# The fourth head's bias moves from TensorE to VectorE in a fused transformer block

### What does this kernel compute?

```python
h = _layernorm(x, axis=-1) * (1 + ca) + sa
# attention: xn is a second layer norm, of h
tok_attn = jnp.einsum('bqhd,bkhd->bhqk', tok_q, tok_k)
attn = (tok_attn + pos_attn[None]) / scale
rel = jnp.arange(S)[None, :] - jnp.arange(S)[:, None] + MAX_LEN
bias = bias_table[rel]
attn = attn + jnp.transpose(bias, (2, 0, 1))[None]
attn = jax.nn.softmax(attn, axis=-1)
out = jnp.einsum('bhqk,bkhd->bqhd', attn, tok_v)
...
x = x + ga * attention(h)
h = _layernorm(x, axis=-1) * (1 + cb) + sb
x = x + gb * ffn(h)      # fp4_linear(gate), fp4_linear(up), silu, fp4_linear(down)
```

### Which lines change?

The bias of head 3 is kept in fp32 with that of the other heads, and PE's identity products are gone. PSUM's four banks are reordered (SLOT), so that heads 0 and 3 are neighbours, and heads 1 and 2. DVE adds the bias of heads 0 and 3 in one instruction over two banks, after both score products. ACT takes their exponential in one instruction, and copies heads 1 and 2 in one; GpSimd adds their bias in one. The subtraction that makes the low halves of the transposed tokens goes from DVE to GpSimd. The centring of the layer norms of batches 2 to 7 goes from DVE (subtract and multiply) to ACT (scale and bias), for which DVE makes the bias -mean x rstd.

```diff
-        H32 = tabs[:, 0:2 * NG * BIASED * TOEP].bitcast(F32).rearrange("p (h x) -> p h x", h=NG * BIASED)
-        HHL = tabs[:, 2 * NG * BIASED * TOEP:].rearrange("p (s g x) -> p s g x", s=2, g=NG)
+        H32 = tabs.bitcast(F32).rearrange("p (h x) -> p h x", h=H)
...
-            return PT[:, kt, 1:3, :] if kt < 2 else PM[:, kt - 2, :, :]
+            return PT[:, kt, 2:4, :] if kt < 2 else PM[:, kt - 2, :, :]
+
+        SLOT = (0, 2, 3, 1)
+
+        def outer(table):
+            return table[:, 0:HG:HG - 1, :]
...
@@ GpSimd
+            def rstd(n, centred=None):
 
                 pool.wait_ge(ln_mv, n + 1)
                 settled(pool)
                 nc.gpsimd.tensor_scalar(ve[:, :], mv[:, :, 1], EPS, None, ALU.add).then_inc(ln_ve, 1)
+                if centred:
+                    pool.wait_ge(*centred)
                 pool.wait_ge(ln_ve, n + 1)
                 nc.gpsimd.tensor_tensor(rs[:, :], ve[:, :], half[:, :], ALU.pow).then_inc(ln_rs, 1)
...
+            def x_low(kc, idx):
+
+                pool.wait_ge(misc_free, idx + 1)
+                nc.gpsimd.tensor_tensor(XnT[:, 1, kc, :], XF[kc], XnT[:, 0, kc, :], ALU.subtract).then_inc(xt_low, 1)
+
+            def add_bias(b, u):
 
                 g, kt = divmod(u, QT)
                 n = b * UNITS + u
                 y0 = P * kt
-                for j in heads:
-                    pool.wait_ge(st_copied, 2 * n + j)
-                    p = middle(kt)[:, j - 1, :]
-                    nc.gpsimd.tensor_tensor(p, p, H32[:, BIASED * g + j, y0:y0 + S][:, ::-1], ALU.add).then_inc(biased_pool, 1)
+                pool.wait_ge(st_copied, n + 1)
+                p = middle(kt)
+                nc.gpsimd.tensor_tensor(p, p, H32[:, HG * g + 1:HG * g + 3, y0:y0 + S][:, :, ::-1], ALU.add)\
+                    .then_inc(biased_pool, 1)
...
-                    add_bias(nb, v, (1,))
+                    add_bias(nb, v)
                 for what, k, g, idx in uses(b, u - 1, last):
                     if what == "m":
                         m_low(k, g, idx)
-                if not late(nb, v):
-                    add_bias(nb, v, (2,))
+                if u == 4 and not last:
+                    for kc in range(KC):
+                        x_low(kc, misc(b, f"xT{kc}"))
                 for what, k, g, idx in uses(b, u - 1, last):
                     if what == "p":
                         qk_low(k, g, idx)
                 if prep:
-                    if u in (5, 16):
-                        rstd(2 * (b + 2) + (u == 16))
+                    if u == 5:
+                        rstd(2 * (b + 2), (ln_xn, QT * (b + 2)))
+                    if u == 16:
+                        rstd(2 * (b + 2) + 1, (ln_xhat, QT * (b + 3)))
...
@@ ACT
-                for j in (1, 2):
-                    nc.scalar.activation(middle(u % QT)[:, j - 1, :], psT[:, j, :], ACT.Copy).then_inc(st_copied, 1)
-
-            def attend(b, u, last):
+                nc.scalar.activation(middle(u % QT), psT[:, 2:4, :], ACT.Copy).then_inc(st_copied, 1)
+
+            def centre_in(src, n, cols, done):
+
+                act.wait_ge(ln_nm, n + 1)
+                for t in cols:
+                    nc.scalar.activation(Xn[:, t, :], src[:, t, :], ACT.Identity, scale=rs[:, t:t + 1],
+                                         bias=nm[:, t:t + 1]).then_inc(done, 1)
+
+            def attend(b, u, last, prep=False):
                 nb, v, n = unit(b, u)
                 act.wait_ge(biased_dve, n + 1)
-                exp_biased(PT[:, v % 2, 0, :], exp_dve)
-                act.wait_ge(st_pe, n + 1)
-                nc.scalar.activation(PT[:, v % 2, 3, :], psT[:, 3, :], ACT.Exp).then_inc(exp_pe, 1)
+                exp_biased(PT[:, v % 2, 0:2, :], exp_dve)
                 if not last or not late(b, u + 1):
                     copy_pool(*unit(b, u + 1)[0:2])
                 if late(nb, v):
-                    act.wait_ge(biased_late, 2 * (v - LATE) + 2)
+                    act.wait_ge(biased_late, v - LATE + 1)
                 else:
-                    act.wait_ge(biased_pool, 2 * n + 2)
+                    act.wait_ge(biased_pool, n + 1)
                 exp_biased(middle(v % QT), exp_pool)
...
+                if prep and u in (6, 7):
+                    if u == 6:
+                        act.wait_ge(misc_ready, misc(b, "xT1") + 1)
+                    centre_in(X, 2 * b, ALL[2 * (u - 6):][:2], ln_xhat)
+                if prep and u == 17:
+                    centre_in(Xn, 2 * b + 1, ALL, ln_xn)
...
@@ DVE
-                nc.vector.tensor_tensor(PT[:, u % 2, 0, :], psT[:, 0, :], H32[:, BIASED * g, y0:y0 + S][:, ::-1], ALU.add)\
+                nc.vector.tensor_tensor(PT[:, u % 2, 0:2, :], psT[:, 0:2, :],
+                                        outer(H32[:, HG * g:HG * (g + 1), y0:y0 + S])[:, :, ::-1], ALU.add)\
                     .then_inc(biased_dve, 1)
...
-                    nc.vector.tensor_tensor(middle(kt)[:, j - 1, :], psT[:, j, :], H32[:, BIASED * g + j, y0:y0 + S][:, ::-1], ALU.add)\
-                        .then_inc(biased_late, 1)
+                nc.vector.tensor_tensor(middle(kt), psT[:, 2:4, :], H32[:, HG * g + 1:HG * g + 3, y0:y0 + S][:, :, ::-1],
+                                        ALU.add).then_inc(biased_late, 1)
...
-            def x_low(kc, idx):
-
-                dve.wait_ge(misc_free, idx + 1)
-                nc.vector.tensor_tensor(XnT[:, 1, kc, :], XF[kc], XnT[:, 0, kc, :], ALU.subtract).then_inc(xt_low, 1)
-
+            def shift_of(b, second, centred):
+
+                n = 2 * (b + 2) + second
+                dve.wait_ge(ln_rs, n + 1)
+                dve.wait_ge(*centred)
+                nc.vector.scalar_tensor_tensor(out=nm[:, :], in0=mv[:, :, 0], scalar=-1.0, in1=rs[:, :], op0=ALU.mult,
+                                               op1=ALU.mult).then_inc(ln_nm, 1)
...
+                if prep and u == 6:
+                    shift_of(b, 0, (ln_xn, QT * (b + 2)))
                 if prep and u == 17:
-                    norm2(b + 2, ALL[:2])
+                    shift_of(b, 1, (ln_xhat, QT * (b + 3)))
                 maxima(kb, kg, tiles[2:3])
-                if not last and u in (3, 4):
-                    x_low(u - 3, misc(b, f"xT{u - 3}"))
                 if prep:
                     if u in (3, 4):
                         norm1_stats(b + 2, ALL[2 * (u - 3):][:2])
-                    if u in (6, 7):
-                        norm1(b + 2, misc(b, "xT1"), ALL[2 * (u - 6):][:2])
                     if u in (12, 15):
                         norm2_stats(b + 2, ALL[2 * (u == 15):][:2])
-                    if u == 17:
-                        norm2(b + 2, ALL[2:])
                 maxima(kb, kg, tiles[3:4])
...
@@ PE
-                n, h, bank = b * UNITS + u, HG * g + j, psT[:, j, :]
+                n, h, bank = b * UNITS + u, HG * g + j, psT[:, SLOT[j], :]
                 if kt == 0 and j == (0 if late(b, u - 1) else 1):
                     pe.wait_ge(m_loaded, 32 * (b * NG + g + 1))
                 if not isinstance(n, int) or n >= 1:
                     if j in (1, 2) and late(b, u - 1):
-                        pe.wait_ge(biased_late, 2 * (u - 1 - LATE) + j)
+                        pe.wait_ge(biased_late, u - LATE)
                     elif j in (1, 2):
-                        pe.wait_ge(st_copied, 2 * n - 2 + j)
+                        pe.wait_ge(st_copied, n)
                     else:
-                        pe.wait_ge(exp_pe if j else biased_dve, n)
-                if j == HG - 1:
-                    y0 = P * kt
-                    for part in range(2):
-                        nc.tensor.matmul(bank, identh[:, :], HHL[:, part, g, y0:y0 + S][:, ::-1], start=(part == 0), stop=False)
+                        pe.wait_ge(biased_dve, n)
                 return nc.tensor.matmul(bank, KS[0:ROWS_ST, h, P * kt:P * (kt + 1)], QS[0:ROWS_ST, h, :],
-                                        start=(j != HG - 1), stop=True)
+                                        start=True, stop=True)
...
-                    score_T(nb, v, 0).then_inc(st_dve, 1)
+                    score_T(nb, v, 0)
                 scores(kb, kg, tiles[0:1])
                 if not late(nb, v - 1):
-                    score_T(nb, v, 3).then_inc(st_pe, 1)
+                    score_T(nb, v, 3).then_inc(st_dve, 1)
                 scores(kb, kg, tiles[1:2])
                 if late(nb, v):
                     weigh(nb, v - 1)
                     if v + 1 < UNITS:
-                        score_T(b, u + 1, 0).then_inc(st_dve, 1)
+                        score_T(b, u + 1, 0)
+                        score_T(b, u + 1, 3).then_inc(st_dve, 1)
                         score_pool(b, u + 1)
-                        score_T(b, u + 1, 3).then_inc(st_pe, 1)
                 else:
                     score_pool(*unit(b, u + 1)[0:2])
```

More of the change, by code:

```diff
@@ L54 @@
 ROWS_ST = 114
-BIASED = HG - 1
 EPS = 1e-5
@@ L120, in adaln_block @@
         ident = sb("ident", [P, P])
```

(86 more changed lines are left out.)

### What did one profiled run look like?

How to read it: one execution, slowest core, us unless ns; L and a number is a source line. 1 busy time by engine, 2 the same in 40 slices (tenths; PEclk the granted TensorE clock), 3 DMA queues, 4 the chain that set the end, 5 groups by cost and what they waited for, 6 DMA issues and landing times. The chain is left out here.

```text
span 1090.0 us, 17981 instructions
## 1 busy us (share of the span) xinstructions
PE 871.2 (80%) x4212; PEld 367.5 (34%) x4212; DVE 893.3 (82%) x2070; ACT 620.5 (57%) x1171; POOL 755.6 (69%) x803
## 2 busy tenths in 40 slices
PE   4415879878887967977987889798878888888887
PEld 1212323322322322322332233232235555555554
DVE  3975787886986886888788698588869999999994
ACT  3331677676865865866776687586733333333332
POOL 2472567756855865866675686576268999999995
PEclk9765799898988998988889898899989999999999
DMA  8991201111211121111111111112010111112111
GB/s 274 333 198 61 77 30 67 52 61 54 72 56 48 49 83 45 53 69 54 63 54 60 55 47 57 55 57 65 16 63 25 49 58 55 60 43 67 53 39 44
DMA packets 56961, 76.89 MB, mean 71 GB/s; under 512 B 6380, under 2 KB 47988, under 8 KB 56904
## 3 DMA queue, kind: packets, MB, share of 16 engines
q1 hardware_dynamic: 51272, 63.74, 18.5%
q10 hardware_dynamic: 5632, 12.59, 3.3%
HBM read 58.08 MB, written 17.97 MB: 70 GB/s over the span
## 5 line engine op out<-in xcount | busy, mean ns | idle before, releaser
L1320 DVE CUSTOM_DVE_ANT_0 PS<-PS,arena 128x512 f32<-128x512 f32 x512 | 348.8, 701 | 104.2 <-PE PS L1694 102.6
L1694 PE MATMUL PS<-KS,QS 112*128 112x512 f16 x512 | 216.5, 426 | 129.5 <-DVE mx L1320 70.0
L672 POOL TENSOR_TENSOR PT<-PT,arena 128x512 f32<-128x512 f32 x120 | 156.5, 1317 | 80.1 <-ACT PT L1056 80.1
L1047 ACT ACTIVATE PT<-PT 128x512 f32<-128x512 f32 x192 | 148.6, 774 | 103.4 <-DVE PT L1346 103.1
L1725 PE MATMUL PS<-QS,KS 114*128 114x512 f16 x512 | 185.5, 405 | 5.1 <-DVE PT L1346 3.3
L672 POOL TENSOR_TENSOR PM<-PM,arena 128x512 f32<-128x512 f32 x120 | 150.0, 1268 | 39.1 <-ACT PM L1056 39.1
L1694 PEld LDWEIGHTS PS<-KS,QS 112*128 112x128 f16 x512 | 51.8, 101 | 346.5 <-DVE mx L1320 265.3
L1746 PE MATMUL PS<-PT,Vc 128*32 128x512 f32 x768 | 152.0, 660 | 1.7 <-ACT PM L1047 0.8
L1817 PE MATMUL PS<-WGU,XnT 128*128 128x512 f16 (+1 forms) x576 | 123.9, 371 | 28.4 <-DVE arena L1526 26.3
L1346 DVE TENSOR_TENSOR PT<-PS,arena 128x512 f32<-128x512 f32 x128 | 87.8, 686 | 42.1 <-PE PS L1725 30.0
L1853 PE MATMUL PS<-WDN,arena 128*128 128x256 f32 (+1 forms) x384 | 99.3, 388 | 3.3 <-ACT arena L1125 3.3
(11 more groups left out here) (167 smaller groups left out, 1580.4 us busy)
## 6 DMA issues: line engine op xcount, KB each, us to landing
qk_d<-QHL SPq DMA_DIRECT2D x32, 256.0 KB, 2.2
QS<-qk_d SPq DMA_DIRECT2D x64, 128.0 KB
KS<-qk_d SPq DMA_DIRECT2D x64, 128.0 KB
arena<-rows_h ACTq DMA_DIRECT2D x4, 1344.0 KB, 10.9
X<-x SPq DMA_DIRECT2D x8, 512.0 KB, 3.7
MODL<-mod_d SPq DMA_DIRECT2D x16, 256.0 KB, 3.6
wraw<-x SPq DMA_DIRECT2D x8, 512.0 KB, 3.6
x_d<-wraw SPq DMA_DIRECT2D x8, 512.0 KB, 3.7
```

What stands on the lines that cost most here:

```text
L672: nc.gpsimd.tensor_tensor(p, p, H32[:, BIASED * g + j, y0:y0 + S][:, ::-1], ALU.add).then_inc(biased_pool, 1)
L1047: nc.scalar.activation(p, p, ACT.Exp).then_inc(done, 1)
L1320: nc.vector.tensor_tensor_reduce(out=psS[:, t % 2, :], in0=psS[:, t % 2, :], in1=G[:, HG * g + t // QT, x0:x0 + S][:, ::-1], scale=1.0, sc ...
L1694: nc.tensor.matmul(psS[:, t % 2, :], QS[0:ROWS_S, h, P * qt:P * (qt + 1)], KS[0:ROWS_S, h, :], start=True, stop=True).then_inc(s_ready, 1)
```

### How long did it take before?

| | |
|---|---|
| time, median of 3 | 1092.07 us (1089.81 to 1092.88) |
| profiled execution: time, span | 1092.14 us, 1090.0 us |
| busy over the span | PE 871.2, DVE 893.3, POOL 755.6, ACT 620.5 us |
| mean granted TensorE clock | 0.906 |
| attention stage | about 110 to 730 us |
| ACT exponential in place, 512 and 1024 columns | 628 and 1067 ns |
| ACT exponential PSUM to SBUF, 512 columns (L1063) | 583 ns |
| ACT copy PSUM to SBUF, 512 columns (L1056) | 596 ns |
| ACT pass over 256 columns (L986) | 422 ns |
| DVE add from PSUM, 256 columns (L1519) | 407 ns |
| GpSimd subtraction for an fp16 low half, 512 columns (L651) | 1232 ns |

### Did it help?

Slower: a run takes 5.7% more time than it did.

The changed kernel takes 1153.9 us (median of 4, 1151.42 to 1156.22) against 1091.45 us before, a ratio of 1.0571 with a 95% interval of 1.0554 to 1.0589: 62 us slower. The range on record ended at 1090.

The account below looks back on a forecast made before the run. The prediction took the attention stage as a loop where DVE and PE wait for each other, neither full. DVE -8, PE's credit -28 and GpSimd +10 us gave net -26 us: 1066 us, range 1042 to 1090.

Parts of the forecast that it names:

- PE's 84 us, of which a third, 28 us, was credited: Attention stage: PE loses 256 identity matmuls, 83.9 us busy; a third, -28 us, credited as less waiting by DVE.
- DVE 8 us lighter, so a little faster: Attention stage: DVE gains 72 us of adds and some 2 of shifts, loses 19.3 of low halves, about 62 of centrings.
- The add's duration, 1.25 us: DVE's bias add over two PSUM banks: 686 ns + 2 x 279 = 1.25 us, +0.56 us x 128 = +72 us.
- GpSimd's low halves as a loss of 10 us: 14 low halves, about 1.2 us each, before the projection PE waits for: 1 to 2 us per batch, +10 us.
- ACT 10 to 15 us lighter: ACT saves 30 to 35 us on merged exponentials and copies; 48 centrings at some 0.42 us give about 20 back.
- The way to the other side: Later two-bank add and exponential lengthen the PE-DVE-ACT chain about 0.3 us a unit: 40 us, near 1110; slower 0.13.

### Why was the prediction wrong?

**The main cause.** The forecast was 1066 us, a gain of 26; the kernel lost 62. The two-bank add (the one DVE instruction that now adds the bias of heads 0 and 3) stands in DVE's in-order program between the unit's start and its first maximum, and PE's third score product of the unit waits for that maximum, because the maxima have only two PSUM banks. The add got 0.54 us longer (1224 ns against 686) and starts later, since it waits for head 3's scores as well as head 0's. A plain unit (the time from one add to the next, in units without layer norm work on DVE and away from the wait for the next batch's k rows) went from 4.28 to 5.13 us. With the first maximum moved ahead of the add and nothing else changed, the kernel took 1092.3 us instead of 1153.9. With everything but the bias move it took 1058.1 us. So the bias move costs 96 us, of which 62 go with the add's place in the order, and the rest of the change gives 32.

**PE's 84 us, of which a third, 28 us, was credited.** This step failed. The identity products ran while DVE made its add and its first maximum, and PE's next product on the maxima's banks couldn't start before that maximum was done anyway. The prediction shared the gain out because both engines were over 80% busy and waited for each other, when the question was which of the two ends the wait at that place. Left out by themselves, the identity products gave 6 us, left a plain unit at 4.28 us, and raised the wait for maxima from 70 to 100 us. The 84 us weren't all PE's time either: the sum of the products' durations counts their overlaps, and PE's busy time fell by 45 us. The credit was out by 22 us.

**DVE 8 us lighter, so a little faster.** This step failed by the most: it set 72 us of added work off against some 80 us of removed work as if both counted alike. Measured apart, the bias move costs 96 us, even with the 6 us that PE's lighter load gives, and the removed work and the merged copies give 32. The sum itself was nearly right (893.8 us busy after, 893.3 before), and it said nothing of the time. The +0.54 us fell on the loop in each of 128 units. The removed centring and low halves (the subtraction that makes the fp16 rest of the transposed tokens) lay in a few units of each batch, and part of what they gave was taken back: PE reaches the next batch's first scores sooner, but the k rows still need 13.0 us from the issue of their load. With the rest of the change alone DVE was busy 67.6 us less, and the wait for these rows grew by 30 us; 32 us were gained. In the changed kernel this wait grew from 28.4 to 49.1 us (78.7 less the 29.6 of the setup).

**The add's duration, 1.25 us.** Right: 1.224 us. The Trainium skill's page "VectorE: DVE Perf Modes", section "The TRN2 errata", gives (N + 151) / 0.96 ns for an fp32 add of N columns and a measured 691 ns for 512. For 1024 columns the formula makes an estimate of 1224 ns. The traces agree, with 686 and 1224.

**GpSimd's low halves as a loss of 10 us.** The traces don't show this loss. The low halves took 1.16 us each on GpSimd against 1.38 on DVE, and the projection's wait for DVE's, 6.2 us before, is gone in the changed kernel. With the rest of the change alone the projection waited 2.9 us for GpSimd's. No run moved them by themselves, so their share of the 32 us isn't known.

**ACT 10 to 15 us lighter.** Wrong in sign: it was busy 11.8 us more. A centring took 0.59 us there, where 0.42 had been taken. PE hardly waits for ACT, so this isn't what the time hangs on.

**The way to the other side.** The prediction named a longer chain behind the two-bank add, 0.3 us a unit and 1110 us, and gave slower a chance of 0.13. The start of the chain was right, its route wasn't: it had the delay go over the exponential on ACT to the weighted sum, while PE hardly waits there (its weighted sums waited 2.6 us for exponentials in the changed kernel, their weight loads 4.4). It goes through DVE's own order to the next maximum: with the add cut back to 512 columns at its late place, the kernel took 1080.8 us (one run) and a plain unit 4.60 us, so that the length is 0.53 us of the 0.86. The other 0.32 is left to the later start, with the merged exponential not told apart. Bringing head 3's product forward on PE gave 37 us (one run), in the same direction; 22 of them are explained by plain units, and some 11 lie in the two units of each batch around the wait for the k rows. That the prediction had the two-bank add's later start in view is to its credit, but it priced the delay at a third of what a plain unit lost.

**What stays open.** With the maximum first, the changed kernel is level with the kernel before and 34 us above the one with the rest of the change that keeps the bias on PE; a plain unit is then 0.29 us longer (4.57 against 4.28). DVE does 0.54 us more work in it, but whether that alone sets it wasn't isolated.

### What carries over to other kernels?

Before work is moved to an engine, find in the timeline which instruction the other engines wait for there, and ask whether the added work will stand ahead of it in the receiving engine's order; the sum of busy times doesn't show this. Merging two instructions makes both wait for the later input and makes the first result as late as the second, so merge where nothing waits, or put what others wait for ahead of it. Work taken from an engine that waits at the next step anyway is worth little (6 us of 84 here): leaving it out for a run tells this in one measurement.

### What did the runs show of the hardware?

The load of the next batch's q and k rows took the same time in both kernels. Its four transfers of 128 KB were issued from 416.50 us before and from 442.42 us after, and the score product that needs them started at 429.48 and 455.42: 13.0 us from first issue in both. With the rest of the change alone it was 13.0 as well (235.67 to 248.63). While they ran, the data moved at 55 GB/s in most slices, with the DMA engines' share at a tenth. The changed kernel around this load (share of the 16 engines in tenths, and GB/s, in 40 slices from 440 to 458 us):

```profile
DMA  0000000010110011111111111117911111000010
GB/s 0 0 0 0 9 1 9 0 18 9 55 55 18 36 55 55 55 55 55 46 55 46 55 55 55 55 55 271 335 59 46 55 50 36 14 0 0 0 18 18
```

The Trainium skill's page "DMA: Bandwidth & Descriptors", section "Rules for kernel authors", says that an outermost dimension of size c below 16 confines a transfer to at most c engines. The source pattern of these loads has an outermost dimension of 2, and the share of a tenth fits that; no run here changed the pattern, so it is a lead and not a finding.

DVE can also be held up beside GpSimd. In the kernel before, two centrings took 3.12 us beside a run of GpSimd adds, and ended at 419.15 us, 0.48 us after those (414.95 + 3.72 = 418.67); seven microseconds later the other two of the same batch took 1.24 us. From the timeline:

```profile
414.95 3.72 POOL L672 TENSOR_TENSOR PM<-PM,arena 128x512 f32<-128x512 f32 x3
...
416.03 3.12 DVE L1202 TENSOR_SCALAR Xn<-X,mv,rs 128x256 f32<-128x256 f32 x2
```

The Trainium skill's page "SBUF — State Buffer", section "Who interferes with whom", says that of GpSimd and a DVE instruction in a two-port mode, which this kind can enter, the one that issues first holds their shared ports for its whole instruction and the other is blocked. These rows agree. Over the whole kernel before, the two kinds of centring had medians of 0.44 and 0.41 us and longest ones of 2.82 and 4.15, so their means of 0.97 and 1.19 us come from a few long ones. On ACT all 48 took 0.58 to 0.60 us. Merging itself paid: GpSimd's add of 1024 columns took 2.36 us, against 1.32 and 1.27 for two of 512, and ACT's copy 1.01 us against two of 0.60.
